# A graph attention layer: edge blocks taken in pairs, and the destination's attention term computed on TensorE instead of gathered

## The chip, the core and the metric

The kernel runs on one core of one Trainium2 chip. The metric is the device time of one execution in microseconds (us), from the first to the last instruction of that core. Engines are named as in the profile: PE is TensorE (PEld its weight loads), DVE is VectorE, ACT is ScalarE, POOL is GpSimd, SP is SyncE, which here only starts transfers.

## What is computed

50000 nodes with 12 x 64 = 768 numbers each, 25000 edges sorted by destination. For every node a projection by W_res is taken; edges add attention-weighted sums of projected source rows; ReLU, a residual and a layer norm follow.

```python
hh = h.reshape(n, H, D)
ft = jnp.einsum('nhd,ed->nhe', hh, W_fc)
a1 = jnp.einsum('nhd,hd->nh', ft, attn_l)
a2 = jnp.einsum('nhd,hd->nh', ft, attn_r)
e = jax.nn.leaky_relu(a1[src] + a2[dst], negative_slope=NEG_SLOPE)
m = jax.ops.segment_max(e, dst, num_segments=n)
ee = jnp.exp(e - m[dst])
denom = jax.ops.segment_sum(ee, dst, num_segments=n)
alpha = ee / denom[dst]
agg = jax.ops.segment_sum(alpha[:, :, None] * ft[src], dst, num_segments=n)
res = jnp.einsum('nhd,ed->nhe', hh, W_res)
return jax.nn.relu((res + agg).reshape(n, H * D))
...
x = _layernorm(x + _L0_gnn_ref(x, ...), axis=-1)
```

## The kernel before

A short prologue turns the weights and builds `w_node`: for each of the C = 6 chunks of 128 features it holds W_res, W_fc and four columns that give a node's attention terms (two heads, as source and as destination).

**Node stage** (L137 to L358, up to about 820 us). 196 groups of 256 rows are loaded, turned on TensorE (L243), multiplied by `w_node` (L232), finished as if the node had no edge, and stored (L201). The 24 attention terms of each row go to a table in DRAM, `attention_terms` (L202).

**Edge stage** (L364 to L737). The edges are cut into blocks of 128. There are 196 blocks of level 0. A destination whose edges cross from one block into the next is passed on with its partial sums and terms to blocks of a higher level (4 of level 1, 1 of level 2); so 201 blocks in all. Each engine walks the blocks in one order, and `step(blk)` writes out what it does at one position: `blk(k)` is the block k positions ahead. Nearly all of level 0 runs in a hardware loop of R = 8 positions, and most buffers have 8 slots. For one block:

- GpSimd (L516) starts indirect DMAs, each for 128 rows: the destination's row of x into `xd` (L520), the destination's and the source's terms into `edge_terms` (L522, L523), the source's row of x into `xs` (L527), all through `gather` (L503), and, six positions later, the scatter of finished rows to the output (L537). A gather into `xd` waits until the block that had its slot has been added up (`res_set`, L519). Every second position it also computes `rstd` (L531).
- SyncE loads `dst_row`, the block's destinations on every partition (L482), and `apart`, which parts the runs of equal destinations (L484), and sends the first and last edge's sums to `passed_terms` (L489).
- VectorE adds the two terms and takes the leaky ReLU (`raw`, `score`, L651, L658). TensorE turns the score to 12 x 128 (L591). VectorE takes the running maximum over each run of equal destinations by a scan forwards and one backwards (L721, L725) and subtracts (L730); ScalarE takes the exponential (L626); TensorE turns weights and maxima back (L558, L559); VectorE copies them to `wmd` (L670), compares destinations to get the 128 x 128 matrix `same` (L735), and TensorE sums the weights by destination (L581). VectorE divides (L694 to L700) and scales the source rows (`y`, L708).
- TensorE sums `y` by node (L552), turns `xd` (L567; ScalarE copies it to `xdT`, L611), and projects both into one accumulation (L586 the node, L595 the sums). VectorE adds up (L637), ScalarE squares (L620), GpSimd gives `rstd`, VectorE normalises (L689), and GpSimd scatters the row (L537).

TensorE takes the parts in the order of L548 to L597: sums, turn back of the weights, turn of `xd`, denominator, node projection, turn of the score, projection of the sums. Rows that must not be written (a destination that goes on in the next block) get an index out of bounds.

## Time and profile before

| | before |
|---|---|
| median of 3 runs (lowest to highest) | 2308.14 us (2307.93 to 2312.3) |
| span of the profiled execution | 2305.7 us |
| mean granted clock of TensorE | 0.949 |
| edge_terms gathers | 392 |
| HBM read, written | 330.18 MB, 237.58 MB |

The table gives whole-program numbers. The two stages have different limits, so the rows further down are read stage by stage: which engine has no free time in a stretch, and which comes next. A group's busy time is the time in which its instructions ran; "idle before" is the time that its engine stood still just ahead of them, with what ended it. Matmul ends are modelled in the profile; the start of one weight load to the start of the next is the firmer measure.

### The profile page before, as it was taken

What the parts mean: (1) busy time and instruction counts of PE and PEld (TensorE: products, weight loads), DVE (VectorE), ACT (ScalarE), POOL (GpSimd) and SP (SyncE); (2) the same over time, 40 slices, a digit from 0 to 9 for tenths busy, and PEclk for the clock granted to TensorE, in tenths of its full rate; (3) what the DMA queues carried; (4) which work ended last, traced back from release to release, by engine and by line L of the source; (5) the groups of instructions that cost most, each with busy time, mean ns of one, the idle gap of its engine ahead of it and who ended that gap; (6) DMA issues with size and microseconds to landing.
All of it is one profiled execution on the core that took longest, in us unless ns stands there. A gap on an engine that the chain in (4) does not pass through costs nothing.

```text
span 2305.7 us, 60439 instructions
## 1 busy us (share of the span) xinstructions
PE 1983.5 (86%) x16541; PEld 1928.0 (84%) x16541; DVE 1664.7 (72%) x5919; ACT 1246.8 (54%) x2187; POOL 1512.2 (66%) x1891
## 2 busy tenths in 40 slices
PE   6999999999999958878888888888888888888885
PEld 6999999999999958777777777777777777777775
DVE  5888888888888847666666666666666666666664
ACT  4888888888888824333333333333333333333342
POOL 2444444444444468777777777777777777777763
PEclk9999999999999979999999999999999999999998
DMA  6999999999999955455555555555555555555541
GB/s 229 387 397 398 399 396 398 397 398 397 398 399 396 388 169 140 131 141 141 149 153 155 159 159 161 160 162 165 164 163 165 167 168 168 168 169 168 171 141 60
DMA packets 180210, 541.82 MB, mean 235 GB/s; under 512 B 59079, under 2 KB 93645, under 8 KB 180164
## 3 DMA queue, kind: packets, MB, share of 16 engines
q1 hardware_dynamic: 119620, 327.83, 39.6%
q0 software_dynamic: 60544, 213.44, 30.1%
q8 instruction: 21, 0.34, 0.1%
q14 instruction: 25, 0.20, 0.0%
HBM read 330.18 MB, written 237.58 MB: 246 GB/s over the span
## 4 chain that ended last, share of the span: by engine, by line
issue 26%; POOL 26%; PE 6%; DVE 3%; POOLq 2%; DVEq 0%; ACT 0%; DMA 0%; ACTq 0%
POOL edge_terms L503 11%; POOL xs L503 5%; POOL out_dram L537 5%; POOL rstd L531 3%; POOL xd L503 2%; PE psum L586 2%; PE psum L595 2%; PE psum L552 1%; DVE top L725 1%; DVE ahead L721 1%; POOLq L503 1%; PE psum L567 1%; POOLq L56 0%; DVE res L637 0%; PE psum L581 0%
## 5 line engine op out<-in xcount | busy, mean ns | idle before, releaser
L232 PE MATMUL psum<-w_node,xT 128*128 128x132 f32 x4704 | 595.6, 277 | 2.5 <-DVE res L290 2.2
L232 PEld LDWEIGHTS psum<-w_node,xT 128*128 128x128 f32 x4704 | 560.5, 191 | 3.0 <-issue 2.4
L503 POOL DMA_INDIRECT edge_terms<-attention_terms,idx x392 | 394.1, 1005 | 119.8 <-issue 109.1
L351 POOL TENSOR_SCALAR negmean<-part 128x1 f32<-128x1 f32 x392 | 199.9, 510 | 411.9 <-DVE res L290 410.7
L260 ACT ACTIVATE junk<-res,negmean 128x768 f32<-128x768 f32 x392 | 367.1, 937 | 118.9 <-POOL negmean L351 118.9
L290 DVE SCALAR_TENSOR_TENSOR res<-psum,xin 128x384 f32<-128x384 f32 x784 | 401.8, 550 | 0.0
L689 DVE TENSOR_SCALAR res<-res,negmean,rstd 128x768 f32<-128x768 f32 x201 | 139.2, 692 | 325.7 <-POOL rstd L531 325.7
L626 ACT ACTIVATE weightT<-below 12x128 f32<-12x128 f32 x201 | 62.0, 309 | 569.7 <-DVE below L730 569.7
L595 PE MATMUL psum<-w_agg,aggT 128*128 128x128 f32 x2412 | 347.4, 301 | 0.0
L552 PE MATMUL psum<-same,y 128*128 128x128 f32 x2412 | 335.7, 294 | 2.2 <-DVE y L708 2.2
L243 PE MATMUL psum<-ident,xin 128*128 128x128 f32 x2352 | 322.4, 274 | 12.3 <-DMA xin<-in_x_dram 12.3
L595 PEld LDWEIGHTS psum<-w_agg,aggT 128*128 128x128 f32 x2412 | 327.3, 215 | 2.2
L552 PEld LDWEIGHTS psum<-same,y 128*128 128x128 f32 x2412 | 322.4, 213 | 2.6 <-DVE y L708 2.6
L586 PE MATMUL psum<-w_node,xdT 128*128 128x128 f32 x2412 | 320.6, 283 | 0.0
L268 ACT COPY xT<-psum 128x768 f32<-128x768 f32 x392 | 305.4, 779 | 8.3 <-PE psum L243 8.3
L607 ACT COPY aggT<-psum 128x768 f32<-128x768 f32 x201 | 160.6, 799 | 257.4 <-PE psum L552 253.5
L537 POOL DMA_INDIRECT out_dram<-res,out_idx x201 | 249.2, 1240 | 61.8 <-issue 48.3
L586 PEld LDWEIGHTS psum<-w_node,xdT 128*128 128x128 f32 x2412 | 287.8, 193 | 0.0
L243 PEld LDWEIGHTS psum<-ident,xin 128*128 128x128 f32 x2352 | 272.0, 141 | 12.5 <-DMA xin<-in_x_dram 12.5
L591 PE MATMUL psum<-ident,score 128*12 128x128 f32 x201 | 57.1, 284 | 245.4 <-DVE wmd L695 245.4
L503 POOL DMA_INDIRECT xd<-in_x_dram,idx x201 | 222.8, 1109 | 67.7 <-issue 65.1
L328 DVE TENSOR_SCALAR res<-res,negmean,rstd 128x768 f32<-128x768 f32 x392 | 264.9, 676 | 1.9 <-POOL rstd L344 1.9
(80 smaller groups left out, 2682.1 us busy)
## 6 DMA issues: line engine op xcount, KB each, us to landing
xin<-in_x_dram SPq DMA_DIRECT2D x196, 768.0 KB, 7.5
out_dram<-res SPq DMA_DIRECT2D x195, 768.0 KB, 5.1
dst_row<-in_dst_rows_dram SPq DMA_DIRECT2D x201, 64.0 KB, 3.7
edge_terms<-attention_terms,idx POOLq DMA_INDIRECT x392, 3.0
attention_terms<-terms SPq DMA_DIRECT2D x195, 24.0 KB, 6.2
apart<-apart_rows SPq DMA_DIRECT2D x201, 6.0 KB
xd<-in_x_dram,idx POOLq DMA_INDIRECT x201, 4.7
out_dram<-res,out_idx POOLq DMA_INDIRECT x201
```

The costliest lines, as they stand in the source:

```text
L232: last = nc.tensor.matmul(ps[:, c // 3, c % 3, :], xT[:, t % 2, c * P:(c + 1) * P], w_node[:, c, :], start=True, stop=True)
L243: last = nc.tensor.transpose(xT_ps(t)[:, c * P:(c + 1) * P], xin[:, s, j, c * P:(c + 1) * P], ident[:])
L260: nc.scalar.activation(junk[:, j, :], res[:, s, j, :], ACT.Square, bias=negmean[:, s, j, :], accum_out=ssq[:, s, j, :]).then_inc(ssq_ready, 1)
L268: nc.scalar.copy(xT[:, t % 2, :], xT_ps(t)).then_inc(xT_copied, 1)
L290: last = nc.vector.scalar_tensor_tensor(out=res[:, s, j, cut].rearrange("p (c w) -> p c w", c=3), in0=ps[:, b, :, 0:2 * D], scalar=0.0, in ...
L328: nc.vector.tensor_scalar(res[:, s, j, :], res[:, s, j, :], negmean[:, s, j, :], rstd[:, s, j, :], ALU.add, ALU.mult).then_inc(out_ready, 1)
L351: nc.gpsimd.tensor_scalar(negmean[:, s, j, :], part[:, s, j, 0:1], part[:, s, j, 1:2], -1.0 / F, ALU.add, ALU.mult).then_inc(mean_ready, 1)
L503: nc.gpsimd.indirect_dma_start(out=dest, out_offset=None, in_=source, in_offset=bass.IndirectOffsetOnAxis(ap=idx[:, b.s, k:k + 1], axis=0) ...
L537: nc.gpsimd.indirect_dma_start(out=out, out_offset=bass.IndirectOffsetOnAxis(ap=out_idx[:, b.s:b.s + 1], axis=0), in_=res2[:, b.s, :], in_ ...
L552: last = nc.tensor.matmul(zT[:, c * P:(c + 1) * P], y[:, b.i, c * P:(c + 1) * P], same[:, b.q, :], start=True, stop=True)
L586: nc.tensor.matmul(proj[:, c * P:(c + 1) * P], xdT[:, b.q, c * P:(c + 1) * P], w_node[:, c, 0:P], start=(c % 4 == 0), stop=False)
L595: last = nc.tensor.matmul(proj[:, c * P:(c + 1) * P], aggT[:, b.q, c * P:(c + 1) * P], w_agg[:], start=False, stop=(c in (3, C - 1)))
```

## The change

**Pairs.** The edge stage walks pairs of blocks (`Pair`, with its blocks in `blks`); `pair(k)` is the pair k positions ahead. What the softmax does is done once for a pair: the scores of its first block lie on partitions 0 to 11, those of the second on 32 to 43 (M2 = 44), so that the scans, the subtraction, the exponential, the two turns back, the copy to `wmd`, the reciprocal, the share and the comparison of destinations are one instruction each for two blocks. `same` and `xdT` get 8 slots instead of 4. Work on whole rows (sums, turns, projections, adding up, scaling, squares, normalising) and all gathers and scatters stay one per block, in a new order on each engine. The two normalisations of a pair now come one behind the other, at the end of VectorE's step.

**The destination's term.** It is not stored, and not gathered any more. As `xdT` holds the destinations' rows already, TensorE multiplies it by `u_dst` (six chunks of 32 columns; in each, the columns of its two heads are filled) and accumulates all in `score_ps`; the source's terms, which are still gathered (`edge_terms`, 12 instead of 24 numbers), are added into it by a product with the identity. VectorE takes the leaky ReLU in two instructions on `score_ps`. The turn of the score goes.

**What follows.** The table in DRAM has 12 numbers a row instead of 24; `w_node` has 130 columns a chunk instead of 132. One memset comes into the prologue, and the memset of `apart` covers all of it, ahead of SyncE's first load. Higher levels start at later pair positions, some of which are empty.

```diff
-PAIR = 2 * D + 4
+PAIR = 2 * D + 2
+M2 = 32 + H
...
-table = nc.dram_tensor("attention_terms", [N, 4 * C], fp32).ap()
+table = nc.dram_tensor("source_terms", [N, H], fp32).ap()
...
+u_dst = sb("u_dst", [P, C, 32])
...
+for i in range(2):
+    h, half_rows = 2 * c + i, slice(i * D, (i + 1) * D)
+    nc.vector.tensor_copy(w_node[half_rows, c, 2 * D + i:2 * D + i + 1], ups[half_rows, h:h + 1]
+                          ).then_inc(s_uc, 1)
+    nc.vector.tensor_copy(u_dst[half_rows, c, h:h + 1], ups[half_rows, H + h:H + h + 1]
+                          ).then_inc(s_uc, 1)
...
-sp.dma_start(dram_rows(table, lap, s, 4 * C)[p0:P], terms[p0:P, s]).then_inc(stored[s], 16)
+sp.dma_start(dram_rows(table, lap, s, H)[p0:P], terms[p0:P, s]).then_inc(stored[s], 16)
...
+score_ps = psum[:, 6 * 512:6 * 512 + P]
+wm_ps = psum[:, 7 * 512:7 * 512 + 128].rearrange("p (t m h) -> p t m h", t=2, m=2)
+den_ps = psum[:, 7 * 512 + 128:7 * 512 + 128 + 2 * H].rearrange("p (m h) -> p m h", m=2)
...
+AHEAD, BEHIND = 4, 3
...
+def step(pair):
+    if b := pair(3):
+        hold(sp, same_set, b.p - RPAIR + 1)
+        hold(sp, top_set, b.p - RPAIR + 1)
+        sp.dma_start(dst_row[:, b.slots, :], rows[b.pick(), 0:P].unsqueeze(0).to_broadcast([P, b.w, P])
+                     ).then_inc(rows_in[b.k], 16)
+        for e in b.blks:
+            sp.dma_start(apart[32 * e.m:32 * e.m + H, b.k, 1:P + 1],
+                         apart_rows[e.pick(), :].to_broadcast([H, P])).then_inc(apart_in[b.k], 16)
+    if (b := pair(1)) and b.level < len(LEVELS) - 1:
+        hold(sp, den_set, b.p + 1)
+        for e in b.blks:
+            to = (slice(2 * e.j, 2 * e.j + 2) if isinstance(e.j, int) else bass.ds(2 * e.j, 2))
+            sp.dma_start(passed_terms[b.level][to, :].rearrange("r (t h) -> r t h", t=2),
+                         wmd[0:P:P - 1, b.k, 1:3, e.m, :]).then_inc(terms_out[b.k], 16)
...
-if b := blk(5):
-    hold(pool, idx_set, b.n + 1)
-    hold(pool, res_set, b.n + 1 - R)
-    gather(b, xd[:, b.s, :], x, 1, xd_in)
-    if not b.level:
-        gather(b, edge_terms[:, b.s, 1, :], table, 1, terms_in)
...
+def step(pair):
+    if b := pair(3):
+        hold(pool, idx_set, b.p + 1)
+        hold(pool, res_set, 2 * b.p - R + 2)
+        for e in b.blks:
+            gather(e, xd[:, e.s, :], x, 1, xd_in)
+        for e in b.blks:
+            if not b.level:
+                gather(e, edge_terms[:, e.s, 0:H], table, 0, terms_in)
+            else:
+                take(e)
+    if (b := pair(2)) and not b.level:
+        for e in b.blks:
+            gather(e, xs[:, e.s, :], x, 0, xs_in)
+    if b := pair(-1):
+        hold(pool, var_set, b.p + 1)
+        nc.gpsimd.tensor_tensor(rstd2[:, b.slots, 0], var2[:, b.slots, 0],
+                                half[:].to_broadcast([P, b.w]), ALU.pow).then_inc(rstd_set, 1)
+    if b := pair(-2):
+        hold(pool, out_idx_set, b.p + 1)
+        for e in b.blks:
+            hold(pool, norm_set, e.n + 1)
+
+            nc.gpsimd.indirect_dma_start(
+                out=out, out_offset=bass.IndirectOffsetOnAxis(ap=out_idx[:, e.s:e.s + 1], axis=0),
+                in_=res2[:, e.s, :], in_offset=None,
...
+def score_pair(b):
+    if not b.level:
+        wait(pe, xdT_set, b.blks[-1].n + 1)
+    for e in b.blks:
+        pe.wait_ge(terms_in[e.s], e.uses)
+    wait(pe, score_set, b.p)
+    if not b.level:
         for c in range(C):
+            for e in b.blks:
+                nc.tensor.matmul(score_ps[32 * e.m:32 * e.m + 32, :], u_dst[:, c, :],
+                                 xdT[:, e.s, c * P:(c + 1) * P], start=(c == 0), stop=False)
+    for e in b.blks:
+        last = nc.tensor.matmul(score_ps[32 * e.m:32 * e.m + H, :], edge_terms[:, e.s, 0:H], ident[:],
+                                start=bool(b.level), stop=True)
+    last.then_inc(score_done, 1)
...
+def step(pair):
+    now, soon, later = pair(), pair(1), pair(2)
+    a, b = (now.blks + [None])[:2] if now else (None, None)
+    la, lb = (later.blks + [None])[:2] if later else (None, None)
+    if a:
+        sum_by_node(a)
+    if la:
+        turn(la)
+    if a:
+        project_node(a)
+        project_sums(a)
+    if soon:
+        wait(pe, alpha_set, soon.p)
+        wait(pe, den_set, soon.p)
+        hold(pe, exp_done, soon.p + 1)
+        hold(pe, below_set, soon.p + 1)
+        nc.tensor.transpose(wm_ps[:, 0, :, :].rearrange("p m h -> p (m h)")[:, 0:M2],
+                            weightT[:, soon.i, :], ident[0:M2, 0:M2])
+        nc.tensor.transpose(wm_ps[:, 1, :, :].rearrange("p m h -> p (m h)")[:, 0:M2],
+                            top[:, soon.i, :], ident[0:M2, 0:M2]).then_inc(wm_done, 1)
+    if b:
+        sum_by_node(b)
+    if soon:
+        pe.wait_ge(wm_set, soon.p + 1)
+        pe.wait_ge(same_set, soon.p + 1)
+        for e in soon.blks:
+            last = nc.tensor.matmul(den_ps[:, e.m, :], same[:, e.s, :], wmd[:, soon.k, 0, e.m, :],
+                                    start=True, stop=True)
+        last.then_inc(den_done, 1)
+    if lb:
+        turn(lb)
+    if b:
+        project_node(b)
+    if later:
+        score_pair(later)
+    if b:
+        project_sums(b)
...
+def soft_top(b):
+    dve.wait_ge(score_done, b.p + 1)
+    wait(dve, score_set, b.p - 1)
+    if not b.level:
+        nc.vector.tensor_scalar(scaled[:, b.i, :], score_ps[0:M2, :], SLOPE, None, ALU.mult
+                                ).then_inc(scaled_set, 1)
+        dve.wait_ge(scaled_set, b.p + 1)
+        nc.vector.tensor_tensor(score[:, b.i, :], score_ps[0:M2, :], scaled[:, b.i, :], ALU.max
+                                ).then_inc(score_set, 1)
+    else:
+        nc.vector.tensor_copy(score[:, b.i, :], score_ps[0:M2, :]).then_inc(score_set, 1)
+    dve.wait_ge(score_set, b.p + 1)
...
+def match(b):
+    dve.wait_ge(rows_in[b.k], b.uses)
+    dve.wait_ge(idx_set, b.p + 1)
+    wait(dve, z_done, 2 * b.p - R + 2)
+    nc.vector.tensor_tensor(same[:, b.slots, :], dst_row[:, b.slots, :],
+                            idx[:, b.slots, 1:2].to_broadcast([P, b.w, P]), ALU.is_equal
+                            ).then_inc(same_set, 1)
...
+def normalise(b):
+    dve.wait_ge(rstd_set, b.p + 1)
+    for e in b.blks:
+        nc.vector.tensor_scalar(res2[:, e.s, :], res2[:, e.s, :], negmean2[:, e.s, :],
+                                rstd2[:, e.s, :], ALU.add, ALU.mult).then_inc(norm_set, 1)
...
+def step(pair):
+    now, soon, later, before = pair(), pair(1), pair(2), pair(-1)
+    if before and before.w > 1:
+        add_up(before.blks[1])
+    if soon:
+        soft_top(soon)
+    if now and now.w > 1:
+        weigh(now.blks[1])
+    if now:
+        add_up(now.blks[0])
+    if before:
+        finish(before)
+    if soon:
+        take_weights(soon)
+    if later:
+        match(later)
+    if b := pair(4):
+        nc.vector.tensor_copy(idx[:, b.slots, :], all_cols[:, b.pick(), :]).then_inc(idx_set, 1)
+    if before:
+        nc.vector.tensor_copy(out_idx[:, before.slots], all_cols[:, before.pick(), 2]
+                              ).then_inc(out_idx_set, 1)
+    if soon:
+        share(soon)
+        weigh(soon.blks[0])
+    if before:
+        normalise(before)
```

## Rows read from the trace of the kernel before

**Rows 1.** The page: span; busy time of each engine, share of the span, instructions.

```profile
span 2305.7 us, 60439 instructions
...
PE 1983.5 (86%) x16541; PEld 1928.0 (84%) x16541; DVE 1664.7 (72%) x5919; ACT 1246.8 (54%) x2187; POOL 1512.2 (66%) x1891
```

**Rows 2.** Table by stretches: length, busy time (count) per engine, clock, DMA share, GB/s.

```profile
100.00:800.00 700.00, 700.00 (x6279) 700.00 (x6278) 601.97 (x2094) 597.50 (x1048) 325.20 (x698) 1.00 1.02 398
821.00:845.00 24.00, 9.78 (x42) 8.20 (x43) 5.56 (x24) 3.81 (x6) 16.92 (x19) 0.50 0.49 131
850.00:880.00 30.00, 29.98 (x260) 28.87 (x260) 23.90 (x89) 15.06 (x27) 23.40 (x24) 1.00 0.61 172
900.00:2200.00 1300.00, 1055.46 (x8407) 1008.52 (x8408) 870.77 (x3138) 505.73 (x893) 1034.68 (x987) 0.93 0.56 159
```

**Rows 3.** Groups by line, GpSimd, 900 to 2200 us: busy, mean ns, idle before.

```profile
L503 POOL DMA_INDIRECT edge_terms<-attention_terms,idx x358 | 359.5, 1004 | 109.4 <-issue 99.0 <-DVE res L637 10.4
L537 POOL DMA_INDIRECT out_dram<-res,out_idx x180 | 225.6, 1253 | 44.5 <-issue 44.1 <-DVE idx L681 0.3
L503 POOL DMA_INDIRECT xd<-in_x_dram,idx x179 | 199.3, 1114 | 54.6 <-issue 54.3 <-DVE res L637 0.3
L503 POOL DMA_INDIRECT xs<-in_x_dram,idx x180 | 184.4, 1024 | 54.8 <-issue 49.6 <-DVE idx L681 5.2
L531 POOL TENSOR_TENSOR rstd<-var,half 128x2 f32<-128x2 f32 x90 | 65.8, 731 | 1.9
```

**Rows 4.** Timeline, TensorE's weight loads, one block at full clock: start, duration.

```profile
854.73 1.42 PEld L595 LDWEIGHTS psum<-w_agg,aggT 128*128 128x128 f32 x12
856.07 1.42 PEld L552 LDWEIGHTS psum<-same,y 128*128 128x128 f32 x12
857.61 0.13 PEld L558 LDWEIGHTS psum<-ident,weightT 12*128 12x128 f32 x1
...
857.83 0.64 PEld L567 LDWEIGHTS psum<-ident,xd 128*128 128x128 f32 x6
858.44 0.30 PEld L581 LDWEIGHTS psum<-wmd,same 128*128 128x128 f32 x2
858.66 1.42 PEld L586 LDWEIGHTS psum<-w_node,xdT 128*128 128x128 f32 x12
860.00 0.09 PEld L591 LDWEIGHTS psum<-ident,score 128*12 128x12 f32 x1
860.11 1.42 PEld L595 LDWEIGHTS psum<-w_agg,aggT 128*128 128x128 f32 x12
```

**Rows 5.** Timeline, TensorE, prologue: two products into different output rows.

```profile
5.42 0.30 PE L112 MATMUL psum<-attn_cols,wtmp 64*64 64x24 f32 x1
5.42 0.30 PE L114 MATMUL psum<-attn_cols,wtmp 64*64 64x24 f32 x1
```

**Rows 6.** Timeline, a row scatter with a normalisation beside it.

```profile
1524.99 0.68 DVE L689 TENSOR_SCALAR res<-res,negmean,rstd 128x768 f32<-128x768 f32 x1 [2.50 <-POOL rstd L531]
...
1525.15 1.45 POOL L537 DMA_INDIRECT out_dram<-res,out_idx  x1 [0.19 <-issue]
```

**Rows 7.** Timeline, VectorE, the steps of its chain at full clock.

```profile
856.38 0.96 DVE L637 SCALAR_TENSOR_TENSOR res<-psum,xd 128x768 f32<-128x768 f32 x1
...
859.35 0.96 DVE L708 TENSOR_TENSOR y<-xs,alpha 128x768 f32<-128x768 f32 x1
...
860.42 0.41 DVE L721 TENSOR_TENSOR_SCAN ahead<-apart,psum 12x128 f32<-12x128 f32 x1
860.86 0.41 DVE L725 TENSOR_TENSOR_SCAN top<-apart,ahead 12x128 f32<-12x128 f32 x1
861.31 0.28 DVE L730 TENSOR_TENSOR below<-psum,top 12x128 f32<-12x128 f32 x1
```

**Rows 8.** Timeline, TensorE: the first sums, and those behind the last level-0 block.

```profile
840.99 2.63 PEld L552 LDWEIGHTS psum<-same,y 128*128 128x128 f32 x12 [0.97 <-DVE y L708]
...
2251.74 1.42 PEld L552 LDWEIGHTS psum<-same,y 128*128 128x128 f32 x12
```

More of the change, by code:

```diff
@@ new lines, in gnn_program, with __init__, pick @@
+            class Pair:
+                def __init__(self, lap, k):
+                    self.lap, self.k = lap + k // RPAIR, k % RPAIR
+                    self.p = RPAIR * self.lap + self.k
+                    static = isinstance(self.p, int)
+                    self.level = max(v for v, f in enumerate(FIRST) if f <= 2 * self.p) if static else 0
+                    self.i = self.k % 2
+                    self.w = 1 if static and 2 * self.p + 1 >= NBLK else 2
+                    self.uses = 16 * (self.lap + 1)
+                    self.blks = [Blk(self, m) for m in range(self.w)]
+                    self.slots = slice(2 * self.k, 2 * self.k + self.w)
+                def pick(self):
+                    n = 2 * self.p
+                    return bass.ds(n, self.w) if not isinstance(n, int) else slice(n, n + self.w)
@@ L453, in gnn_program @@
-            block_of = {p: n for n, p in at_step.items()}
-            assert all(at_step[n + 1] == at_step[n] + 1 for n in range(0, NBLK - 1, 2))
+            NPAIR = -(-NBLK // 2)
+            at_step = {}
+            for p in range(NPAIR):
+                level = max(v for v, f in enumerate(FIRST) if f <= 2 * p)
+                start = at_step[p - 1] + 1 if p else 0
+                if level:
+                    last_j = min(2 * p + 1, NBLK - 1) - FIRST[level]
+                    start = max(start, at_step[needs(level, last_j) // 2] + 3)
+                at_step[p] = start
@@ L508, in take @@
                     def take(b):
-                        for q in range(4):
-                            pool.wait_ge(terms_out[q], 16 * len(range(q, needs(b.level, b.j) + 1, 4)))
+                        for k in range(RPAIR):
+                            pool.wait_ge(terms_out[k], 32 * len(range(k, needs(b.level, b.j) // 2 + 1, RPAIR)))
                         e0, e1 = b.j * P, min((b.j + 1) * P, 2 * LEVELS[b.level - 1])
-                        pool.dma_start(edge_terms[0:e1 - e0, b.s, 0, :], passed_terms[b.level - 1][e0:e1, :]
-                                       ).then_inc(terms_in[b.s], 32)
@@ new lines, in sum_by_node, with turn @@
+                    def sum_by_node(b):
+                        pe.wait_ge(y_set, b.n + 1)
+                        wait(pe, aggT_set, b.n)
+                        for c in range(C):
+                            last = nc.tensor.matmul(zT[:, c * P:(c + 1) * P], y[:, b.i, c * P:(c + 1) * P],
+                                                    same[:, b.s, :], start=True, stop=True)
+                        last.then_inc(z_done, 1)
+                    def turn(b):
+                        pe.wait_ge(xd_in[b.s], b.uses)
+                        wait(pe, xdT_set, b.n)
+                        if b.level:
+                            wait(pe, sums_taken, b.n - LEVELS[0])
+                        for c in range(C):
+                            last = nc.tensor.transpose(turned[:, c * P:(c + 1) * P],
+                                                       xd[:, b.s, c * P:(c + 1) * P], ident[:])
+                        last.then_inc(xd_turned, 1)
+                        if b.level:
+                            pe.wait_ge(passed_set, needs(b.level, b.j) + 1)
+                            pe.wait_ge(xdT_set, b.n + 1)
+                            e0, e1 = b.j * P, min((b.j + 1) * P, 2 * LEVELS[b.level - 1])
+                            for c in range(C):
+                                last = nc.tensor.transpose(turned[0:e1 - e0, c * P:(c + 1) * P],
+                                                           passed_sums[b.level - 1][:, c, e0:e1], ident[:])
+                            last.then_inc(sums_turned, 1)
@@ new lines, in project_node, with project_sums @@
+                    def project_node(b):
+                        wait(pe, res_set, b.n)
+                        for c in range(C):
+                            nc.tensor.matmul(proj[:, c * P:(c + 1) * P], xdT[:, b.s, c * P:(c + 1) * P],
+                                             w_node[:, c, 0:P], start=(c % 4 == 0), stop=False)
+                    def project_sums(b):
+                        pe.wait_ge(aggT_set, b.n + 1)
+                        for c in range(C):
+                            last = nc.tensor.matmul(proj[:, c * P:(c + 1) * P], aggT[:, b.q, c * P:(c + 1) * P],
+                                                    w_agg[:], start=False, stop=(c in (3, C - 1)))
+                        last.then_inc(proj_done, 1)
```

424 lines of the change are left out of this document (154 added, 270 removed).

## The prediction

> **What bounds the kernel now.** I read the page first, for the span and the busy shares [rows 1]: 2305.7 us, with no engine above 86%. That share says nothing by itself, because the program has two stages with different limits. The table by stretches separates them [rows 2]. Up to about 820 us (the node stage) the DMA engines are full, share 1.02 with 398 GB/s, and TensorE is busy throughout. From 821 us on (the edge stage) the DMA share is 0.56, VectorE is busy 870.8 of 1300 us and TensorE 1055.5, so none of these is full.
>
> The engine that is full in the edge stage is GpSimd, which the busy share hides (80%), because the time between two indirect DMAs is booked as idle. The groups of its lines between 900 and 2200 us show it [rows 3]: busy 359.5 + 225.6 + 199.3 + 184.4 + 65.8, idle ahead of them 109.4 + 44.5 + 54.6 + 54.8 + 1.9, together 1299.8 of 1300 us. Of the idle time nearly all is ended by "issue", some 0.30 us ahead of each DMA: no other engine is being waited for. So GpSimd sets the pace: 180 blocks in 1300 us, 7.22 us a block, 14.44 us for two.
>
> What comes next if GpSimd gets faster? At 850 to 880 us the row scatters have not begun, GpSimd issues only four DMAs a block, and TensorE is the bound, at a granted clock of 1.00 (2.4 GHz) [rows 2]. Its order there can be read off weight load by weight load [rows 4]: from 854.73 to 860.11 one block, 5.38 us. It splits into sums by node 1.34 (twelve passes, 0.112 each), a gap of 0.20 ahead of the 12-row transposes (857.61 is 1.54 after 856.07, twelve passes are 1.34), the two transposes 0.22, the turn of xd 0.61, the denominator 0.22, the node projection 1.34, the score transpose 0.11, the projection of the sums 1.34. So today TensorE needs 5.38 where GpSimd needs 7.22.
>
> **The change part by part.** I count per pair of blocks from here.
>
> GpSimd: one of the five indirect DMAs of a block goes, the destination's terms. One such gather with the idle time ahead of it is (359.5 + 109.4) / 358 = 1.31 us [rows 3]; two less leave 14.44 - 2.62 = 11.82. The other gathers and scatters stay as they are, only grouped. The holds ahead of them fall from nine to six a pair; I give them nothing, as the gap is 0.30 with and without one. One thing is new: both normalisations of a pair run back to back, right behind rstd, where the first scatter starts. Today one of two does: released by rstd, the normalisation starts at 1524.99, and the scatter that starts at 1525.15 takes 1.45 [rows 6]; with a mean of 1.25 [rows 3] the other scatter of a pair takes 1.06. With two behind each other it can be hit by nothing more (11.82) up to the whole second normalisation, 0.68 (12.5). I take 12.1, 0.3 more: one further overlap of the size of the first (0.39), less what the other normalisation costs GpSimd today, where it meets some other DMA. In its own sentence: the Trainium skill, SBUF — State Buffer, Who interferes with whom, says of the port pair that VectorE and GpSimd share that whoever is first holds it for its whole instruction and the other fully blocks; by that rule the scatter waits for both, 12.5; for one normalisation the row shows 0.39 of a possible 0.52 (1525.15 to its end at 1525.67), so by that rule the trace agrees nearly.
>
> TensorE: the four large parts stay, 2 x (3 x 1.34 + 0.61) = 9.26. The softmax transposes come once a pair: 0.20 + 0.22 = 0.42. Denominators 0.44. The score transposes go (2 x 0.11). New is the score group: 12 products of the 32 columns of u_dst with xdT, then 2 with the gathered terms against the identity, each of two passes, 28 in all. A pass that streams 128 columns takes 0.112 even with only 12 columns of weights, by the score transpose (860.00 to 860.11) [rows 4]. The products of the two blocks go to output rows 0 to 31 and 32 to 63, other columns of the array. The only rows of that kind are in the prologue, where L112 and L114 write rows 0 to 63 and 64 to 127: both start at 5.42 [rows 5], side by side. So 28 passes are between 14 steps (15 with one step of offset), 1.68, and 28, 3.14. I take 1.68, because rows 5 are the same construction. Around it I put the gap seen ahead of another shape of weights, 0.20, and 0.10 behind; bounds 0 and 0.4. Score group 1.98. Waits inside TensorE's order: the denominator comes behind the second sums and needs the weights that VectorE copies only after adding up the first block; by the order this is late by 0.1. Sum 9.26 + 0.42 + 0.44 + 1.98 + 0.1 = 12.2 a pair.
> In sentences of its own: the Trainium skill, TensorE: Matmul & The Clock Gate, Part 3 (packing small matmuls), gives a measured 2.38 for three column tiles instead of 3; by that yield two tiles would be 1.59 instead of 2 and the score group about 0.3 longer, an estimate from that page that adds 29 us over 98 pairs. Rows 5 show no such loss, but with 24 columns only.
>
> The score group also adds a wait: it needs xdT of the pair after next, which ScalarE copies after the second turn. Queued behind it is the projection of the second block's sums, and VectorE's adding up waits for that. By the order the turn ends some 1.3 us ahead (the node projection lies between), and landing plus copy take about 1.1, so it is hidden by 0.2; if ScalarE is late, TensorE stands still by what is missing.
>
> VectorE: per pair it loses one of two of the two scans and of below, 1.1 [rows 7], and more short steps than it gains; it gains two steps on the score in PSUM, of about below's 0.28 each, and a longer match. It falls from 9.7 (870.8 over 90 pairs) to at most 9.2 of 12.2, so its sum binds nothing; its order may. The chain that matters: adding up the last block of a pair (0.96), then the new scaled and score steps, the scans at 0.44 each, below, then y (0.96) [rows 7]: some 4.3 us after TensorE ends a pair, while TensorE needs y of the second block only after sums, turn, two projections and transposes, 5.05 us. Hidden by 0.7; if it comes later, TensorE waits by the difference.
>
> SyncE's queue now issues one dst_row transfer of double size, two of apart and two of passed_terms a pair, and stands at den_set of the next pair before it asks for further rows; as it asks for the rows a whole pair step before the match, some 12 us, I give it nothing; should they come late, match and the denominator wait. The gathers of xd and the terms are likewise asked for a whole step before the turn.
>
> A loop through GpSimd is new. Its step begins when VectorE has added up the last block of the pair before (the slots of xd are used again after four pairs). Six gathers of 1.41, 1.31 and 1.33, twice each, 8.1; rstd 0.75; two normalisations 1.35; adding up 1.0; with hand-overs 11.5. That is under 12.1, so it doesn't bind, but it has only 0.6 to spare.
>
> Node stage: the stored terms shrink from 24 to 12 KB of 1560 KB a group, where DMA is full. By bytes 0.8% of 800 us, 6 us; by descriptors, whose count stays, 0. I take 2. The products with 130 instead of 132 columns lie under DMA. The fifth memset of the prologue lies under the weights' arrival.
>
> Fill: the first sums start at 840.99 today [rows 8], with the clock at its half level [rows 2]. Now two score groups at that level, 4 us each, come first; and the first step of twice the length runs partly at it. I add 12.5 (bounds 0 and 20): the regular steps are counted from 853.5. Tail: from the end of the last block of level 0 (2251.74 [rows 8]) to the end are 54.0 us; the five blocks of the higher levels now lie in three pairs on six places with empty ones between. I take 58 (46 to 66).
>
> **The sum.** The slower of TensorE at 12.2 and GpSimd at 12.1, which wait for each other once a pair: I take 12.3, 0.1 for two limits this close. 853.5 + 98 x 12.3 + 58 = 2116.9 us of span, less 2 for the node stage 2114.9. The median of 2308.14 is 2.4 above the profiled span, which I add: 2117.
>
> **The rivals.**
> Column groups one behind the other: the score group is 28 x 0.112 + 0.3 = 3.44, the pair 13.7, and 853.5 + 98 x 13.7 + 58 + 0.4 = 2254. For it: rows 5 have 24 columns and short weights. Against it: equal starts.
> GpSimd behind two normalisations, at 12.5 to 12.9 with the loop: 2137 to 2176. The Trainium skill's rule on the shared pair, named above, gives this one. For it: 1.45 in rows 6.
> GpSimd alone at 11.82, TensorE at 11.8 without gaps: 2070. For it: nothing proves the gap around the score group.
> Slower than before: a change of column group makes the array run empty, as a change of row shape seems to (0.20 in rows 4). The order alternates between the two blocks, 14 products, 14 x 0.20 = 2.8 more than one behind the other, 16.5 a pair: 2529. It is slower than now once the score group passes 14.44 - 10.22 = 4.2 us. Against it: rows 5 have no such gap.
> The change doing nothing, GpSimd being held elsewhere: excluded by 1299.8 of 1300, unless the new loop reaches 14.4, which needs gathers of 1.85 instead of 1.35 us; I count it with the slower ones.
>
> **How the numbers follow.** Forecast 62 in 100, GpSimd behind the normalisations 12, the low one 8, column groups in sequence 10, slower than before 8. The range takes in the first three with their bounds, 2060 to 2200. Faster by over 0.2% (what a measurement here can tell) is 0.91, the same 0.01, slower 0.08.
>
> **What would show it.** Two edge_terms gathers gone per pair; regular steps of 12.2 to 12.4 us; TensorE almost without idle time, its clock at 1.00 instead of 0.93; the score passes of the two blocks starting in pairs, the group 1.7 to 2.1 us long. Right in size but for another cause: GpSimd still at 100% of its time. Wrong: a score group of over 3 us, a wait of TensorE for xdT, a first scatter of 2 us, a long wait of VectorE for rstd that delays adding up.

## The result, and the profile after

The changed kernel takes **2093.8 us** (median; 2093.2 to 2095.0) where the kernel before takes 2309.3 beside it: ratio **0.907**, interval 0.905 to 0.908. Predicted were 2117, in a range of 2060 to 2200.

The page of the kernel after, to be held against [rows 1]:

```profile
span 2092.3 us, 61648 instructions
...
PE 2016.0 (96%) x18894; PEld 1955.7 (93%) x18894; DVE 1514.7 (72%) x4919; ACT 1206.0 (58%) x2087; POOL 1343.7 (64%) x1696
```

The table by stretches of the kernel after, columns as in [rows 2]:

```profile
100.00:800.00 700.00, 700.00 (x6303) 700.00 (x6302) 600.11 (x2101) 600.04 (x1051) 330.12 (x700) 1.00 1.02 396
821.00:845.00 24.00, 15.20 (x99) 12.14 (x100) 6.43 (x20) 3.40 (x5) 18.51 (x19) 0.57 0.68 186
850.00:880.00 30.00, 30.00 (x303) 28.62 (x303) 17.54 (x56) 13.03 (x22) 16.00 (x15) 1.00 0.44 115
900.00:2000.00 1100.00, 1096.33 (x10705) 1046.30 (x10705) 750.61 (x2263) 476.08 (x817) 884.50 (x817) 1.00 0.64 187
```

The node stage's row is nearly as before. In the edge stage TensorE went from 1055 of 1300 us to 1096 of 1100, and its clock from 0.93 to 1.00: it hardly waits any more. But GpSimd is full too. Its groups by line from 900 to 2000 us, columns as in [rows 3]:

```profile
L527 POOL DMA_INDIRECT xd<-in_x_dram,idx x182 | 222.9, 1225 | 58.4 <-issue 58.4
L563 POOL DMA_INDIRECT out_dram<-res,out_idx x182 | 221.8, 1219 | 45.1 <-issue 45.1
L527 POOL DMA_INDIRECT xs<-in_x_dram,idx x182 | 192.9, 1060 | 55.5 <-issue 55.5
L527 POOL DMA_INDIRECT edge_terms<-source_terms,idx x180 | 181.6, 1009 | 54.9 <-issue 29.9 <-DVE out_idx L830 19.5 <-DVE var L802 5.5
L556 POOL TENSOR_TENSOR rstd<-var,half 128x2 f32<-128x2 f32 x91 | 66.5, 731 | 2.0
```

Busy and idle add up to 1101.6 of 1100 us, for 91 pairs: 12.1 us a pair. Against [rows 3], half the edge_terms gathers are gone (180 for 182 blocks, 358 for 179), the scatter has become a little shorter (1.253 to 1.219), but the gather of xd longer (1.114 to 1.225) and that of xs too (1.024 to 1.060).

TensorE's weight loads over one pair, as in [rows 4]:

```profile
1503.21 0.14 PEld L644 LDWEIGHTS psum<-ident,weightT 44*128 44x128 f32 x1
1503.27 0.14 PEld L646 LDWEIGHTS psum<-ident,top 44*128 44x128 f32 x1
1503.46 1.41 PEld L577 LDWEIGHTS psum<-same,y 128*128 128x128 f32 x12
1504.79 0.53 PEld L654 LDWEIGHTS psum<-wmd,same 128*128 128x128 f32 x4
1505.16 0.72 PEld L587 LDWEIGHTS psum<-ident,xd 128*128 128x128 f32 x6
1505.85 1.42 PEld L602 LDWEIGHTS psum<-w_node,xdT 128*128 128x128 f32 x12
1507.39 1.24 PEld L621 LDWEIGHTS psum<-xdT,u_dst 128*32 128x32 f32 x24
1508.61 0.21 PEld L624 LDWEIGHTS psum<-ident,edge_terms 128*12 128x12 f32 x4
1509.04 1.42 PEld L608 LDWEIGHTS psum<-w_agg,aggT 128*128 128x128 f32 x12 [0.21 <-issue]
1510.37 1.42 PEld L577 LDWEIGHTS psum<-same,y 128*128 128x128 f32 x12
1511.71 0.69 PEld L587 LDWEIGHTS psum<-ident,xd 128*128 128x128 f32 x6
1512.43 1.41 PEld L602 LDWEIGHTS psum<-w_node,xdT 128*128 128x128 f32 x12
1513.76 1.42 PEld L608 LDWEIGHTS psum<-w_agg,aggT 128*128 128x128 f32 x12
1515.30 0.14 PEld L644 LDWEIGHTS psum<-ident,weightT 44*128 44x128 f32 x1
```

One pair is 12.09 us here, from 1503.21 to 1515.30; over 95 pairs the mean is 12.13, and the first regular ones take 12.04. The 24 passes of the products (L621) take 1.22, 0.051 each, less than half a pass of the other groups (1.33 / 12 = 0.111). The new score group, with the gap of 0.20 ahead of it (the projection of 1.34 ends at 1507.19) and 0.21 behind, takes 1507.19 to 1509.04, 1.85.

Where GpSimd's time went shows in two timelines of the kernel after side by side. First GpSimd:

```profile
1510.38 1.45 POOL L563 DMA_INDIRECT out_dram<-res,out_idx  x1 [0.19 <-issue]
1512.14 1.00 POOL L563 DMA_INDIRECT out_dram<-res,out_idx  x1 [0.31 <-issue]
...
1514.91 1.35 POOL L527 DMA_INDIRECT xd<-in_x_dram,idx  x1 [0.31 <-issue]
...
1526.85 1.68 POOL L527 DMA_INDIRECT xd<-in_x_dram,idx  x1 [0.31 <-issue]
```

Then VectorE:

```profile
1510.23 1.27 DVE L808 TENSOR_SCALAR res<-res,negmean,rstd 128x768 f32<-128x768 f32 x2 [2.97 <-POOL rstd L556]
...
1514.43 0.94 DVE L738 TENSOR_TENSOR y<-xs,alpha 128x768 f32<-128x768 f32 x1
...
1526.70 0.95 DVE L738 TENSOR_TENSOR y<-xs,alpha 128x768 f32<-128x768 f32 x1
```

The first scatter takes 1.45 with two normalisations beside it, exactly what it took with one [rows 6], and the second takes 1.00. The second gather of xd is long when it starts inside y: begun 0.48 after y's start it takes 1.35, begun 0.15 after it 1.68. The earlier it starts within y, the longer it is.

### The profile page after: what moved, and what is told of

Same layout as the page of the kernel before. It is cut to its first block, busy times and chain, and to the rows that moved or that the text cites. A ratio compares the mean times of both kernels' runs of the same rounds, so it can differ in the third digit from the quotient of the medians.

```text
span 2092.3 us, 61648 instructions
## 1 busy us (share of the span) xinstructions
PE 2016.0 (96%) x18894; PEld 1955.7 (93%) x18894; DVE 1514.7 (72%) x4919; ACT 1206.0 (58%) x2087; POOL 1343.7 (64%) x1696
## 4 chain that ended last, share of the span: by engine, by line
PE 56%; issue 2%; POOL 1%; DVE 1%; ACT 1%; DMA 0%; POOLq 0%; DVEq 0%; ACTq 0%
PE psum L577 13%; PE psum L608 13%; PE psum L602 13%; PE psum L621 7%; PE psum L587 6%; PE psum L654 2%; PE psum L624 1%; PE psum L644 1%; POOL xs L527 0%; ACT xdT L678 0%; DMA xd<-in_x_dram,idx 0%; POOL out_dram L563 0%; PE psum L646 0%; DVE res L718 0%; POOL rstd L556 0%
## 5 line engine op out<-in xcount | busy, mean ns | idle before, releaser
L236 PE MATMUL psum<-w_node,xT 128*128 128x130 f32 x4704 | 592.6, 275 | 2.4 <-DVE res L294 2.2
L577 PE MATMUL psum<-same,y 128*128 128x128 f32 x2412 | 315.8, 281 | 3.1 <-DVE y L738 3.1
L608 PE MATMUL psum<-w_agg,aggT 128*128 128x128 f32 x2412 | 312.1, 279 | 0.0
L602 PE MATMUL psum<-w_node,xdT 128*128 128x128 f32 x2412 | 306.6, 277 | 2.1 <-DVE res L718 2.1
L608 PEld LDWEIGHTS psum<-w_agg,aggT 128*128 128x128 f32 x2412 | 284.9, 192 | 21.1 <-issue 21.1
L577 PEld LDWEIGHTS psum<-same,y 128*128 128x128 f32 x2412 | 288.6, 194 | 9.1 <-DVE y L738 3.3
L527 POOL DMA_INDIRECT xd<-in_x_dram,idx x201 | 243.9, 1214 | 76.6 <-issue 62.9
L527 POOL DMA_INDIRECT xs<-in_x_dram,idx x196 | 208.3, 1063 | 59.7 <-issue 59.1
L527 POOL DMA_INDIRECT edge_terms<-source_terms,idx x196 | 198.5, 1013 | 59.7 <-issue 33.5
L718 DVE SCALAR_TENSOR_TENSOR res<-psum,xd 128x768 f32<-128x768 f32 x201 | 191.8, 954 | 52.6 <-PE psum L608 51.7
```

The lines of the kernel that those rows point to most:

```text
L236: last = nc.tensor.matmul(ps[:, c // 3, c % 3, :], xT[:, t % 2, c * P:(c + 1) * P], w_node[:, c, :], start=True, stop=True)
L527: nc.gpsimd.indirect_dma_start(out=dest, out_offset=None, in_=source, in_offset=bass.IndirectOffsetOnAxis(ap=idx[:, b.s, k:k + 1], axis=0) ...
L577: last = nc.tensor.matmul(zT[:, c * P:(c + 1) * P], y[:, b.i, c * P:(c + 1) * P], same[:, b.s, :], start=True, stop=True)
L602: nc.tensor.matmul(proj[:, c * P:(c + 1) * P], xdT[:, b.s, c * P:(c + 1) * P], w_node[:, c, 0:P], start=(c % 4 == 0), stop=False)
L608: last = nc.tensor.matmul(proj[:, c * P:(c + 1) * P], aggT[:, b.q, c * P:(c + 1) * P], w_agg[:], start=False, stop=(c in (3, C - 1)))
```

## The experiments

Each ratio is to the kernel before, run beside it. Differences to the change are between medians; by the ratios they come out up to 4 us otherwise, as the kernel before took 2304.8 to 2309.3 beside the several kernels, and where that matters both are given. My theory after the result: TensorE and GpSimd stand at the same 12.1 us a pair, the products run side by side in TensorE's columns, and the gain is GpSimd's missing gathers.

**Do the two blocks' products run side by side?** The same products, one block after the other:

```
-  for c in range(C):
-      for e in b.blks:
+  for e in b.blks:
+      for c in range(C):
```

> The changed kernel with the twelve products of the score group in another order: all six of a pair's first block, then all six of its second, instead of alternating. Theory (two column groups run side by side only because neighbours in the order go to different ones): the products need 24 passes of 0.112 us, 2.7 us a pair instead of the 1.23 measured, so a pair takes about 13.5 us instead of 12.1 and the kernel about 2094 + 98 x 1.45 = 2236 us. Rival (a pass with 32 columns of weights is short by itself, whatever its neighbour): no change, 2094 us.

Measured: 2177.5, ratio 0.944 (0.943 to 0.946), 84 us slower than the change. Weight loads of this kernel, one score group:

```profile
1503.14 1.91 PEld L621 LDWEIGHTS psum<-xdT,u_dst 128*32 128x32 f32 x22
1504.94 0.10 PEld L624 LDWEIGHTS psum<-ident,edge_terms 128*12 128x12 f32 x2
1505.05 0.22 PEld L621 LDWEIGHTS psum<-xdT,u_dst 128*32 128x32 f32 x2
1505.27 0.20 PEld L624 LDWEIGHTS psum<-ident,edge_terms 128*12 128x12 f32 x2
1505.68 1.42 PEld L608 LDWEIGHTS psum<-w_agg,aggT 128*128 128x128 f32 x12 [0.21 <-issue]
```

From 1503.14 to 1505.27 there are 26 passes, 0.082 each, against 0.051 in turns. So the order of the loops is worth 0.9 us a pair, which is the whole 84 us: passes that follow each other in different column groups run side by side, at least in part. Which part of a pass runs beside its neighbour's, the loading of its weights or the streaming, isn't shown. The rival holds in part too: a pass with 32 columns of weights is shorter by itself, 0.082 against the 0.111 of the groups with 128. My figure for one pass alone (0.112) was too high, so the theory's 2236 was too far.

**Which of the two engines sets the pace?** The products left out, then the gather of the source's terms left out, then both.

```
-  nc.tensor.matmul(score_ps[32 * e.m:32 * e.m + 32, :], u_dst[:, c, :], ...
```

> The changed kernel without the twelve products with u_dst, so the destination's term is left out of the scores. TensorE has 1.4 us a pair less to do (10.6 instead of 12.04). Theory (TensorE and GpSimd are both full, GpSimd at most 0.1 behind): GpSimd keeps the pace, and the pair falls by 0 to 0.3 us: 2065 to 2094 us. Rival (TensorE alone sets the pace, and the GpSimd lines only look full): 98 x 1.4 less, about 1957 us.

Measured: 2086.6, ratio 0.905 (0.903 to 0.906): only 7 us less (4 by the ratios) for 1.22 us of TensorE a pair, in the theory's range. TensorE now waits for VectorE's adding up, which stands behind the normalisation and so behind GpSimd's rstd (waits of this kernel, 900 to 1900 us: in total, times, longest):

```profile
DVE res L803 <- POOL rstd L556: 250.0, 83, 4.3
...
PEld psum L602 <- DVE res L713: 109.1, 81, 2.7
```

```
-  if not b.level:
-      gather(e, edge_terms[:, e.s, 0:H], table, 0, terms_in)
```

> The changed kernel without the gather of the source's terms at level 0, so these are left out of the scores; TensorE does all that it did. GpSimd has 2 x 1.31 us a pair less. Theory (TensorE's own need is the 12.04 us of the first pairs, against 12.12 on the average): 98 x 0.08 less, 2086 us. Rival (GpSimd sets the pace, TensorE is stretched to it): clearly less, 2060 us or below.

Measured: 2090.0, ratio 0.906 (0.905 to 0.908), 4 us less (1 by the ratios) for 2.62 us of GpSimd a pair, where the theory had 8. Now GpSimd waits for the slots of xd, and TensorE is full (waits of this kernel, same stretch):

```profile
POOL xd L527 <- DVE res L719: 263.4, 83, 3.5
DVE res L719 <- PE psum L606: 247.0, 166, 2.5
```

> The kernel after without the twelve products of u_dst and without the gather of the source's terms (both parts of the score are left out; level 0's scores are then constants). Theory, two limits that lie close together: leaving out either one alone gave 4 to 8 us, since the other one was full; leaving out both must give far more. GpSimd falls to 12.1 - 2.6 = 9.5 us per pair, TensorE to 12.1 - 1.3 = 10.8, so TensorE binds at 10.8: 2094 - 98 x 1.3 = 1967, to be read as 1940 to 1990, with TensorE full and GpSimd waiting. Rival, a third loop (the chain of VectorE steps from scores to weights, or VectorE's wait for rstd) holds the pair at about 12 us whatever the two engines do: 2075 or more, with idle time on all engines.

Measured: 1958.9, ratio 0.850 (0.848 to 0.851), 135 us below the change where either alone gave 7 and 4, and in the theory's range. The table by stretches has TensorE busy 997 of 1000 us:

```profile
900.00:1900.00 1000.00, 996.97 (x8727) 949.70 (x8726) 778.74 (x2317) 487.00 (x836) 684.75 (x647) 1.00 0.68 207
```

So the two engines are two limits less than 0.1 us a pair apart, and without these two loads nothing else binds above 10.8 us.

**Is the gain the gather, or the pairs?** First the pairs without what replaces the gather:

```
+  gather(e, dst_terms[:, e.s, :], table, 1, terms_in)
```

> The pairs of blocks alone: the destination's terms are gathered again as before, 392 small gathers instead of 196 (into a spare tile that nothing reads), and the twelve products are left out, so the destination's part of the score is missing. Theory, GpSimd's queue set the time before and the pairs take nothing from it but 90 of 180 rstd steps: 12.04 + 2 x 1.31 = 14.7 us per pair, 2087 + 98 x 2.62 = 2344, or 2300 to 2350, no faster than the kernel before. Rival, the pairs shorten the step by themselves (fewer softmax steps on VectorE and TensorE): 2200 or less.

Measured: 2347.1, ratio 1.018 (1.017 to 1.020). Pairs alone are 42 us **slower** than the kernel before, in the theory's range. GpSimd's groups, 900 to 1900 us:

```profile
L528 POOL DMA_INDIRECT xd<-in_x_dram,idx x136 | 166.7, 1226 | 43.2 <-issue 43.2
...
L528 POOL DMA_INDIRECT edge_terms<-source_terms,idx x135 | 144.9, 1073 | 41.1 <-issue 34.7 <-DVE out_idx L827 6.4
```

xd takes 1.226 against 1.114 and edge_terms 1.073 against 1.004 [rows 3]: 0.22 and 0.14 a pair, 35 us over 98 pairs and most of the 42. Then the other way round, the kernel before with one gather less and nothing in its place:

```
-  gather(b, edge_terms[:, b.s, 1, :], table, 1, terms_in)
```

> The kernel before, block by block, without the gather of the destination's terms; their place stays zero, so they are left out of the scores. Nothing else is changed: no pairs, no products. Theory (the gathers of GpSimd are what the time was made of): 7.22 - 1.31 = 5.91 us a block, which is still over TensorE's 5.38, so 196 x 1.31 = 257 us less, 2052 us. Rival (without the pairs a wait between VectorE and TensorE takes over, such as that of the score transpose): 2094 us or more.

Measured: 2047.0, ratio 0.888 (0.886 to 0.889). The 196 gathers are worth 258 us, 1.32 each, as the theory said. The change keeps 215 of them. Whether the products would do as well without the pairs, block by block, wasn't run.

**What holds GpSimd, and can both limits be lowered?** Two edits, each tried alone. The first moves the normalisation to ScalarE, with rstd ahead of the gathers of xs:

```
-  nc.vector.tensor_scalar(res2[:, e.s, :], res2[:, e.s, :], negmean2[:, e.s, :], rstd2[:, e.s, :], ALU.add, ALU.mult)
+  nc.vector.tensor_tensor(shift2[:, b.slots, 0], negmean2[:, b.slots, 0], rstd2[:, b.slots, 0], ALU.mult)
...
+  nc.scalar.activation(res2[:, e.s, :], res2[:, e.s, :], ACT.Identity, bias=shift2[:, e.s, :], scale=rstd2[:, e.s, :])
```

> The kernel after with the normalisation on ScalarE instead of VectorE (one activation per block with scale and shift; VectorE only works out the shift), and the rstd step of GpSimd ahead of the gathers of xs. Nothing is left out. Theory, TensorE binds and GpSimd is right behind it: the first scatter falls from 1.45 to 1.0 us, GpSimd by 0.45 per pair, and the time hardly moves, as when the source's terms were left out: 2084 to 2094, with TensorE full and idle time on GpSimd. Rival, the collisions of GpSimd with VectorE hold the pair: 98 x 0.4 = 40 us less, about 2055. Other rival: ScalarE now stands in a wait for rstd when TensorE wants the sums copied: 2110 or more.

Measured: 2087.1, ratio 0.906 (0.904 to 0.907), in the theory's range. Not as the theory said, GpSimd is still full: the scatters fell to 1.01, but rstd, moved, rose from 0.73 to 1.40. The second edit gives each block two column groups, and VectorE adds the two halves, in one more step:

```
-  for c in range(C):
-      for e in b.blks:
-          nc.tensor.matmul(score_ps[32 * e.m:32 * e.m + 32, :], u_dst[:, c, :], ...
+  for c in range(C // 2):
+      for h in range(2):
+          for e in b.blks:
+              g, cc = 32 * (2 * h + e.m), c + h * (C // 2)
+              nc.tensor.matmul(score_ps[g:g + 32, :], u_dst[:, cc, :], ..., tile_position=(0, g))
```

> The kernel after with the products of each block split over two column groups of TensorE, three chunks in each, so that four 32-column groups take turns instead of two; VectorE adds the two halves (one more step per pair, 0.28 us). Nothing is left out. Theory A, passes of different column groups run side by side, and four groups more so than two: the 24 passes fall from 1.22 us (0.051 each) towards 0.6, TensorE's pair from 12.1 to 11.5, and GpSimd, full as well, keeps it at 12.0: 2080 to 2088, with GpSimd full and TensorE waiting. Theory B, two groups already reach the rate at which passes are issued or weights loaded: the 24 passes stay at 1.2 us and the time at 2090 to 2098.

Measured: 2116.0, ratio 0.918 (0.917 to 0.919): 22 us slower than the change, outside both ranges. TensorE did what theory A said (weight loads):

```profile
1507.73 0.59 PEld L624 LDWEIGHTS psum<-xdT,u_dst 128*32 128x32 f32 x24
1508.31 0.21 PEld L628 LDWEIGHTS psum<-ident,edge_terms 128*12 128x12 f32 x4
```

24 passes in 0.58, 0.024 each, 3.4 times the rate of one group (0.082 each). But GpSimd sets the pace: its five groups, busy and idle, fill 1000.8 of 1000 us, TensorE is busy 947 of them, and the gathers became longer (groups by line, 900 to 1900 us):

```profile
L528 POOL DMA_INDIRECT xd<-in_x_dram,idx x162 | 211.3, 1304 | 51.7 <-issue 51.7
L564 POOL DMA_INDIRECT out_dram<-res,out_idx x162 | 197.8, 1221 | 40.2 <-issue 40.2
```

The pair from 1502.91 to 1515.17 is 12.26 us. GpSimd's rstd releases the normalisation, and through it y, so with GpSimd in the lead y comes where the second gather of xd starts: it takes 1.69 us at 1502.91 and 1.72 at 1515.17, a step later. That this is y's doing was tested by giving y one input in SBUF instead of two, all else as it was but for a wait:

```
-  alpha = buf("alpha", [P, 2, 2, H])
+  alpha = psum[:, 7 * 512 + 256:7 * 512 + 256 + 4 * H].rearrange("p (i m h) -> p i m h", i=2, m=2)
...
+  hold(pe, y_set, 2 * soon.p)
   nc.tensor.transpose(wm_ps[:, 0, :, :]...
```

> The kernel with four column groups and VectorE's normalisation (the one that came out at 2116, with GpSimd full) with one thing changed: alpha lies in PSUM instead of SBUF, so that y, the product of xs and alpha, has one input in SBUF instead of two; for that TensorE's two transposes of the softmax now wait until y is done (0.4 us of TensorE's pair that no longer lie beside y). Nothing is left out. Theory, it is y's two inputs in SBUF that hold the second gather of xd, 1.7 us instead of 1.0: that gather falls to about 1.0, GpSimd's pair from 12.26 to 11.56, TensorE's pair with the transposes behind y is at most 11.9, so 2116 - 98 x 0.4 to 0.7 = 2047 to 2077. Rival, the gather is long for another reason (its place behind the scatters, or the DMA engines): it stays at 1.7 us, and the time at 2110 or more.

Measured: 2046.4, ratio 0.887 (0.885 to 0.889): 70 us less, just below the theory's range. Its groups by line:

```profile
L565 POOL DMA_INDIRECT out_dram<-res,out_idx x172 | 209.8, 1220 | 42.6 <-issue 42.6
L529 POOL DMA_INDIRECT xd<-in_x_dram,idx x172 | 177.6, 1032 | 54.8 <-issue 54.8
```

xd fell from 1.304 to 1.032, the scatter, which y doesn't touch, stayed at 1.22. The gather didn't move out of y's way. Here is one in the kernel with alpha in SBUF:

```profile
1515.05 0.94 DVE L742 TENSOR_TENSOR y<-xs,alpha 128x768 f32<-128x768 f32 x1
...
1515.17 1.72 POOL L528 DMA_INDIRECT xd<-in_x_dram,idx  x1 [0.31 <-issue]
```

And one with alpha in PSUM:

```profile
1509.12 0.94 DVE L744 TENSOR_TENSOR y<-xs,psum 128x768 f32<-128x768 f32 x1
...
1509.27 1.01 POOL L529 DMA_INDIRECT xd<-in_x_dram,idx  x1 [0.31 <-issue]
```

Both begin less than 0.2 us into a y of 0.94. So y's second input in SBUF is what held the gather. Last, both edits together, with rstd ahead of the gathers of xs, between them and behind them. The one between:

```
+  gather(b.blks[0], xs[:, b.blks[0].s, :], x, 0, xs_in)
   hold(pool, var_set, b.p + 1)
   nc.gpsimd.tensor_tensor(rstd2[:, b.slots, 0], ...
+  gather(b.blks[1], xs[:, b.blks[1].s, :], x, 0, xs_in)
```

> Both relieved: four column groups for the products (TensorE's 24 passes in 0.59 us instead of 1.24, as run on its own) together with the normalisation on ScalarE and rstd ahead of the gathers of xs. Nothing is left out. Theory, two limits: TensorE falls to 12.1 - 0.65 = 11.5 us per pair; GpSimd, with no scatter of 1.45 us, but with rstd at 1.4 where it falls into VectorE's y, stays at about 12.0, so 2094 - 98 x 0.1 to 0.3 = 2065 to 2085 with GpSimd full. Rival, TensorE alone binds and GpSimd follows: 98 x 0.6 less, about 2035.

> The same with GpSimd's rstd between the two gathers of xs, where VectorE's y should be over. Nothing is left out. Theory, an instruction of GpSimd is held while VectorE's y runs: rstd falls from 1.4 to 0.73 us and GpSimd to 11.4 us per pair, so that both engines stand near 11.5: 2094 - 98 x 0.6 = 2035, to be read as 2025 to 2055. Rival, the hold only moves on to the gather that now meets y, with 0.25 to 0.7 us: 2060 to 2080.

> The same with rstd behind both gathers of xs, as in the kernel after, so that rstd comes 1.3 us later to ScalarE. Nothing is left out. Theory, ScalarE stands idle 2.2 us ahead of the copy of the sums and the normalisation of two blocks takes 1.95: it just fits, and the time is that of the kernel with rstd between the gathers, within 10 us. Rival, the later normalisation holds up the copy of the sums and TensorE behind it: 98 x 0.3 or more above it, that is 30 us or more.

Measured: rstd ahead of the gathers of xs 2022.4, ratio 0.877 (0.875 to 0.878); between them **2021.9**, 0.876 (0.875 to 0.878); behind them 2032.2, 0.881 (0.880 to 0.882). All three beat the change, the best by 72 us. The first came out below even its rival's 2035: rstd is at 0.73 there, as it no longer begins inside y in the shorter step. The second is 3 us below its theory's range, with rstd at 0.73 as that said. In the second TensorE is full again, at 11.4 us a pair (table by stretches):

```profile
900.00:1900.00 1000.00, 1000.00 (x10364) 954.53 (x10362) 680.10 (x2199) 631.74 (x966) 794.59 (x791) 1.00 0.68 199
```

GpSimd is full too in all three (busy and idle of its groups add up to 1001 of 1000 us). The third differs from the kernel with four groups alone only in who normalises, and is 84 us faster: with no normalisation on VectorE its scatters take 1.021 instead of 1.221, and xd 1.170 instead of 1.304. The place of rstd between and behind the gathers makes 10 us; that ScalarE holds up TensorE (30 us or more) is refuted.

## Why the prediction was right, and where it missed

The terms of the sum, predicted and measured, by the profiled execution:

| term | predicted | measured | difference, us |
|---|---|---|---|
| start of the regular steps, node stage included | 851.5 | 842.4 | -9.1 |
| 98 pairs | 12.3 each | 12.13 each | -16.7 |
| tail | 58 | 61.2 | +3.2 |
| median over span | 2.4 | 1.5 | -0.9 |

They make the 23.5 us between 2117.3 and 2093.8. The measured start is the end of the last block of level 0, at 2031.13, less 98 x 12.13.

**What bounds before: right. What bounds after: half right.** GpSimd's queue was full, and one gather less was worth 258 us by itself (1.32 each, predicted 1.31). That TensorE takes its place is half of what came: TensorE is full, but so is GpSimd (1101.6 of 1100 us), which the prediction named as the sign of a result right in size but for another cause. The runs with one load left out show that either engine alone would hold the pair near 12.1, so the time by itself doesn't tell which of the two bounds it; the sum had put them 0.1 apart. Right were the clock of 1.00, VectorE's order (TensorE waits for adding up 2 us in all from 900 to 2000 us) and the hidden wait for xdT.

**TensorE at 12.2: right, by parts that miss both ways.** The pair shown has 12.09. The 28 passes of the score group take 1.22 + 0.22 (predicted 1.68), but the gap behind them is 0.21, not 0.10; the group is 1.85 instead of 1.98. The denominators take 0.37 (0.44), the turns of xd 0.69 and 0.72 (0.61 each), gap and transposes 0.45 (0.42), the six large parts 8.01 (8.04), and the late denominator (0.1) didn't come: -0.11 in sum.
The prediction weighed, from the Trainium skill, TensorE: Matmul & The Clock Gate, Part 3, a yield of 2.38 for three column tiles. By that figure two tiles would yield 1.59, an estimate; here two yield 0.082 / 0.051 = 1.61, so the trace agrees, and four yield 0.082 / 0.024 = 3.4. What fell away is the 29 us worked out from it, since they were put on a pass of 0.112, and a lone one takes 0.082.

**GpSimd at 12.1: the size was right by luck, the step wrong.** I took 0.3 for a second normalisation that lengthens the scatter. It didn't: 1.45 and 1.00, mean 1.219 against 1.253 [rows 3], -0.07 a pair. In its place the gathers grew, xd by 2 x 0.111 and xs by 2 x 0.036, +0.29, because they now meet y. That y holds them is shown, in the kernel with four column groups, by alpha in PSUM. Two wrong terms of about the same size stood for each other. The step that failed is "The other gathers and scatters stay as they are, only grouped": I looked for the new collision only where VectorE's new neighbour was, not where each of VectorE's long instructions would fall in a step of another length.
The Trainium skill, SBUF — State Buffer, Who interferes with whom, was drawn on for the normalisations. Its rule is that whoever is first holds the shared pair for its whole instruction, and that is one normalisation, not two: that the scatter waits for both by the rule was my extension of it, and the runs don't bear it out. The first normalisation begins at 1510.23 and takes half of the 1.27, so it ends at about 1510.87, an estimate; held until then, the scatter begun at 1510.38 takes 0.49 + 1.00 = 1.49, and the row shows 1.45, so the trace nearly agrees with the rule. Held to the end of both at 1511.50 it would have taken 2.1. Why the second normalisation doesn't hold it again wasn't tried. The same section of the Trainium skill says that an instruction of VectorE with two inputs in SBUF contends with one of GpSimd that reads SBUF; the trace agrees (1.72 us with two inputs in SBUF, 1.01 with one).

**Two limits this close, +0.1: mis-sized.** The mean of 12.13 is 0.04 above the pair shown, and leaving out GpSimd's gather, so that TensorE alone binds, gives 1 to 4 us, 0.01 to 0.04 a pair. With TensorE's -0.11 this makes the 0.17 by which a pair is shorter than forecast.

**Fill and node stage: too long.** The node stage ends 4.8 us earlier, where I took 2: GpSimd's first memset of the edge stage is at 817.03,

```profile
817.03 0.52 POOL L522 MEMSET apart<- 44x516 f32 x1 [5.39 <-POOLq L198]
```

and at 821.87 in the kernel before. That is nearer to the 6 us that the bytes gave than to nothing. The fill was sized at 12.5 and is 6.0: the first sums start at 842.18 instead of 840.99 [rows 8], 1.2 later for a start 4.8 earlier. A score group at the lower clock (0.50 granted from 839 to 842 us, 1.2 GHz) takes 3.1 with the gap behind it (839.04 to 842.18), not 4 (weight loads):

```profile
839.04 2.32 PEld L621 LDWEIGHTS psum<-xdT,u_dst 128*32 128x32 f32 x24 [1.13 <-ACT xdT L678]
841.40 0.36 PEld L624 LDWEIGHTS psum<-ident,edge_terms 128*12 128x12 f32 x4
842.18 2.64 PEld L577 LDWEIGHTS psum<-same,y 128*128 128x128 f32 x12 [0.42 <-issue]
```

**The rivals.** Column groups in sequence: refuted by the 84 us that a sequence costs. Two normalisations: refuted by 1.45 and 1.00. GpSimd alone at 11.82: excluded by TensorE's 12.04. A drain at every change of group: 0.051 a pass leaves no room for 0.20. The loop through GpSimd, put at 11.5, didn't bind: the idle time ahead of the gathers of xd is all ended by issue, none by adding up. A sign that I had named for wrong did appear, VectorE's wait for rstd, 3.0 us in each pair. By itself it costs nothing as long as adding up isn't late; in the kernel with four groups it is, and TensorE's weight loads wait 0.7 us a pair for it.

## What to carry to other kernels

When an engine that paces a stage is relieved, work out the next limit to a tenth and then ask whether two engines tie: here either engine's relief alone gave under 10 us, both together 72 in a complete kernel. Busy time alone doesn't say what an instruction of GpSimd costs beside VectorE: lay every long instruction of VectorE against GpSimd's queue in the new order, above all those with two inputs in SBUF, and give them to ScalarE or move an input to PSUM. Narrow products take less of TensorE when they are spread over all column groups, in turns; that gains time only once the other engine is relieved too (four groups alone were 22 us slower than two).

## What the runs showed of the hardware

- Passes with 32 columns of weights and 128 columns streamed, in turns over one, two and four column groups: 0.082, 0.051 and 0.024 us each.
- Ahead of and behind a group of such passes stands a gap of some 0.2 us in which TensorE waits for nothing.
- GpSimd's gathers of 1.00 us take up to 1.7 when they begin inside VectorE's y of 0.95 us with both inputs in SBUF, and 1.01 in the same place with one of the inputs in PSUM. rstd, 0.73 us, took 1.40 in the mean where it was moved beside y.
- A scatter that begins inside the first of two normalisations back to back takes 1.45, as beside one alone: it waits for the first and not for the second.
